# Four graph layers, transform first, with adjacency blocks as the stationary operand

**Profiler page.** The page is one execution under the profiler, slowest core; times in us unless marked ns, Lnnn a source line. Parts: engine busy times, 40 slices in busy tenths (PEclk is TensorE's granted clock), DMA queues, the critical chain, the costliest instruction groups (busy, mean ns, idle before and its releaser), DMA issues. The chain is left out here.

```text
span 1806.4 us, 54177 instructions
## 1 busy us (share of the span) xinstructions
PE 1375.2 (76%) x24310; PEld 1140.7 (63%) x24310; DVE 1158.6 (64%) x1477; ACT 885.8 (49%) x1469; POOL 24.0 (1%) x36
## 2 busy tenths in 40 slices
PE   0467777289595666279994389999997899999993
PEld 0256667245344323244454389999997899999993
DVE  1789999601305543850016798887979988788782
ACT  0269888311202100320011367788785778888881
POOL 1300000000000000000000000000000000000000
PEclk9968888689798799689997699999999999999996
DMA  0349898665283596128850222233231222323221
GB/s 23 100 128 279 269 276 272 201 215 185 103 301 119 234 369 238 55 83 302 297 172 1 83 61 86 59 91 91 62 87 42 83 55 89 91 62 91 62 62 43
DMA packets 159482, 249.26 MB, mean 138 GB/s; under 512 B 15040, under 2 KB 130237, under 8 KB 159242
## 3 DMA queue, kind: packets, MB, share of 16 engines
q1 hardware_dynamic: 158826, 244.87, 41.6%
q0 software_dynamic: 416, 0.85, 0.2%
HBM read 182.04 MB, written 63.65 MB: 136 GB/s over the span
## 5 line engine op out<-in xcount | busy, mean ns | idle before, releaser
L1680 PE MATMUL fPN<-VAL,MA 128*128 128x66 bf16 x15000 | 670.8, 196 | 37.2 <-DVE MA L1581 35.3
L1506 ACT ACTIVATE MA<-AROW,UP 128x640 bf16<-128x640 f32 x750 | 563.6, 821 | 153.2 <-PE fPN L1684 148.2
L1680 PEld LDWEIGHTS fPN<-VAL,MA 128*128 128x128 f16 x15000 | 579.2, 99 | 45.2 <-DVE MA L1581 35.0
L1684 PE MATMUL fPN<-VAL,fAC 128*128 128x132 bf16 (+1 forms) x3750 | 440.6, 227 | 0.7 <-issue 0.7
L1102 PE MATMUL PA<-AB,HS 128*128 128x512 f16 x1750 | 353.8, 364 | 59.4 <-DVE AB L945 39.8
L1581 DVE TENSOR_TENSOR MA<-MA,fAC 128x2560 f16<-128x2560 bf16 x250 | 371.1, 1484 | 28.1 <-DMA fAC<-adj_sd_f 10.0
L1102 PEld LDWEIGHTS PA<-AB,HS 128*128 (+1 forms) x1750 | 162.6, 100 | 250.6 <-issue 61.1
L1684 PEld LDWEIGHTS fPN<-VAL,fAC 128*128 128x128 f16 x3750 | 252.7, 99 | 0.0
L1033 ACT ACTIVATE AG<-PA,SC 128x512 f32<-128x512 f32 (+1 forms) x16 | 8.4, 609 | 389.2 <-PE PZ L1114 389.2
L959 DVE TENSOR_SCALAR AG<-PA,SC 128x512 f32<-128x512 f32 x12 | 8.3, 744 | 277.8 <-PE PZ L1114 277.8
L540 ACT ACTIVATE SG<-PW 128x400 f16<-128x400 f32 x400 | 168.5, 546 | 32.7 <-PE PW L466 32.7
(11 more groups left out here) (223 smaller groups left out, 927.9 us busy)
## 6 DMA issues: line engine op xcount, KB each, us to landing
AB<-adj_sd_f SPq DMA_DIRECT2D x100, 800.0 KB, 4.4
adj_ds_f<-SDS SPq DMA_DIRECT2D x25, 800.0 KB, 8.7
AB<-adj_ds_f SPq DMA_DIRECT2D x25, 800.0 KB, 8.1
AB<-adj_t_f SPq DMA_DIRECT2D x25, 800.0 KB, 4.4
fAC<-adj_sd_f SPq DMA_DIRECT2D x125, 160.0 KB, 2.2
fAC<-adj_ds_f SPq DMA_DIRECT2D x125, 160.0 KB, 2.2
adj_sd_f<-SG SPq DMA_DIRECT2D x12, 1600.0 KB, 7.6
adj_t_f<-SG SPq DMA_DIRECT2D x12, 1600.0 KB, 13.4
```

Source lines behind the costliest of these rows:

```text
L1506: ins = nc.scalar.activation(MA[:, k % SLOTS, h, :].bitcast(BF16), AROW[:, n % 2, h, :], ACT.Relu, bias=UP[:, w, h, k:k + 1], scale=LIFT)
L1680: nc.tensor.matmul(PN[:, bank, h * 2 * CH1:(h + 1) * 2 * CH1].rearrange("p (i n) -> p i n", i=2), MA[:, slot, h, here], pair, start=False, ...
L1684: ins = nc.tensor.matmul(PN[:, bank, 2 * SIDE:2 * SIDE + wide], AC[:, slot, here], VAL[part][:, at, SIDE:SIDE + wide], start=False, stop=F ...
```

**Starting point.**

- median of 3 runs: 1824.39 us (1821.6 to 1825.49)
- the profiled execution's own time, and its span: 1808.23 us, 1806.4 us
- mean granted clock of TensorE: 0.906
- busy in the span: PE, PEld, DVE, ACT: 1375.2, 1140.7, 1158.6, 885.8 us
- L1102, all passes of the four layers: x1750: 353.8 us busy
- L945, the sum of the two adjacency rows: x25: 45.4 us busy, 63.5 us idle before, for the DMA of AB
- graph attention, L1680 and L1684: x18750: 670.8 and 440.6 us busy (they overlap)

**Reference program.**

```python
h = relu(layernorm(x))                                   # 3125 x 128, fp32
h1 = relu(h @ W_self1 + (sum_sd(h) / deg) @ W_neigh1 + b1)
x = x + (h1 @ W_self2 + (sum_sd(h1) / deg) @ W_neigh2 + b2)
h = relu(layernorm(x))
o = leaky(h @ W_self.T + leaky((sum_sd+ds(h) / deg_all) @ W_neigh.T))
x = x + o / norm(o)
h = relu(layernorm(x))
x = x + relu(sum_sd(h @ W_ctrl.T + b_ctrl) + sum_t0(h @ (W_data - W_ctrl).T + b_data - b_ctrl) + h @ W_own.T + b_own)
...                                                      # then two graph attentions over relu(layernorm(x))
```

**Patch.**

- The four layers become one block. Each layer first multiplies H by its own and its neighbour weights side by side (`map_to`), adds the bias, and splits the neighbour part into two fp16 parts (`lay_out`). A unit is two tiles, in the last layer one.
- In a pass a 128 x 128 block of the adjacency is stationary and 128 columns of the split summand move, once for each part: 1,250 matmuls where there were 350. The sums stand untransposed in seven banks.
- Behind a pass VectorE drains the first three banks and ScalarE the last four, with the scale and the degree in one factor (RS). The rest of the layer and the next normalisation go by quads (four tiles) and are woven into the next pass, as are the transposes and weight products of the tiles to come.
- The scales no longer come from the data but from bounds on the weights. They are computed once, behind the adjacency, and multiplied into the weights.
- The loads of the edge lists, of 127 partitions each, are split at partition 112.

```diff
+LOADS = ((0, 112), (112, P - 1))
...
-                sp.dma_start(dsts[0:P - 1, :], a["dst"][0:body].rearrange("(p q) -> p q", q=EPP)).then_inc(s["dsts"], 16)
+                for lo, up in LOADS:
+                    sp.dma_start(dsts[lo:up, :], a["dst"][lo * EPP:up * EPP].rearrange("(p q) -> p q", q=EPP)).then_inc(s["dsts"], 16)
...
                 for to, name in ((srcs, "src"), (typs, "edge_type_2")):
-                    sp.dma_start(to[0:P - 1, :], a[name][0:body].rearrange("(p q) -> p q", q=EPP)).then_inc(s["inputs"], 16)
+                    for lo, up in LOADS:
+                        sp.dma_start(to[lo:up, :], a[name][lo * EPP:up * EPP].rearrange("(p q) -> p q", q=EPP)).then_inc(s["inputs"], 16)
...
+                nc.vector.tensor_tensor(SQ[:, :, :], W[:, 0:9, :], W[:, 0:9, :], ALU.mult).then_inc(s["scales"], 1)
...
+                step(nc.vector.tensor_scalar(SC[:, :, 1], spans[:, :], 1.0 / 8192.0, None, ALU.mult))
+                step(nc.vector.reciprocal(SC[:, :, 0], SC[:, :, 1]))
+                for l, i in enumerate((1, 3, 5)):
+                    nc.vector.tensor_scalar(W[:, i, :], W[:, i, :], SC[:, l, 0:1], None, ALU.mult)
...
+                    def drain(l):
+                        dve.wait_ge(passed, l)
+                        for g in range(BY_VECTOR):
+                            nc.vector.tensor_tensor(quad(T1, g), bank_of(g).rearrange("p (t d) -> p t d", d=D), inner(RS[:, l - 1, quad_cols(g)], D), ALU.mult).then_inc(drained_v, 1)
...
+                    def outputs(l, g):
+                        t1, t2, x = quad(T1, g), quad(T2, g), quad(X, g)
+                        drained(l + 1, g)
+                        if l == RELU:
+                            nc.vector.tensor_tensor(t2, t1, own(l, g), ALU.add).then_inc(summed, 1)
+                            return
+                        if l == SAGE:
+                            step(nc.vector.tensor_tensor(t2, t1, own(l, g), ALU.add))
+                            step(nc.vector.tensor_tensor(x, x, t2, ALU.add))
+                            return
+                        step(nc.vector.scalar_tensor_tensor(out=t2, in0=t1, scalar=SLOPE, in1=t1, op0=ALU.mult, op1=ALU.max))
+                        step(nc.vector.tensor_tensor(t1, t2, own(l, g), ALU.add))
+                        nc.vector.scalar_tensor_tensor(out=t2, in0=t1, scalar=SLOPE, in1=t1, op0=ALU.mult, op1=ALU.max).then_inc(leaked, 1)
+                        dve.wait_ge(rooted, 2 * g + 1)
+                        step(nc.vector.reduce_sum(nrm[:, quad_cols(g)], t1, axis=AX.X))
+                        nc.vector.tensor_scalar(nrm[:, quad_cols(g)], nrm[:, quad_cols(g)], EPS_NORM * EPS_NORM, None, ALU.max).then_inc(leaked, 1)
+                        dve.wait_ge(rooted, 2 * g + 2)
+                        step(nc.vector.reciprocal(nrm[:, quad_cols(g)], nrm[:, quad_cols(g)]))
+                        step(nc.vector.tensor_tensor(t1, t2, inner(nrm[:, quad_cols(g)], D), ALU.mult))
+                        step(nc.vector.tensor_tensor(x, x, t1, ALU.add))
+                    def centre(l, g):
+                        if l:
+                            outputs(l - 1, g)
+                        if l == SAGE:
+                            return
+                        step(nc.vector.reduce_sum(mu[:, quad_cols(g)], quad(X, g), axis=AX.X))
+                        step(nc.vector.tensor_scalar(mu[:, quad_cols(g)], mu[:, quad_cols(g)], -1.0 / D, None, ALU.mult))
+                        nc.vector.tensor_tensor(quad(T1, g), quad(X, g), inner(mu[:, quad_cols(g)], D), ALU.add).then_inc(centred, 1)
+                    def normed_quads(l, g):
+                        return (l - (l > SAGE)) * QUADS + g
+                    def normalize(l, g):
+                        if l == SAGE:
+                            return
+                        dve.wait_ge(squared, normed_quads(l, g) + 1)
+                        nc.vector.reduce_sum(var[:, quad_cols(g)], quad(T2, g), axis=AX.X).then_inc(vars_, 1)
+                        dve.wait_ge(deviation, normed_quads(l, g) + 1)
+                        step(nc.vector.reciprocal(std[:, quad_cols(g)], std[:, quad_cols(g)]))
+                        nc.vector.scalar_tensor_tensor(out=quad(H, g), in0=quad(T1, g), scalar=0.0, in1=inner(std[:, quad_cols(g)], D),
+                                                       op0=ALU.max, op1=ALU.mult).then_inc(ready_h, 1)
+                    def lay_out(l, unit):
+                        if unit is None:
+                            return
+                        u, tiles = unit
+                        at = slice(tiles[0], tiles[-1] + 1)
+                        n, wide = len(tiles), WIDTH[l]
+                        if l != NORMED:
+                            dve.wait_ge(mapped, u + 1)
+                            got = PZ[:, 0:n * wide].rearrange("p (t j d) -> p t j d", t=n, d=D)
+                            if l == TYPED:
+                                nc.vector.tensor_tensor(WH[:, at, :, :], got, B[:, 2:5, :].unsqueeze(1), ALU.add).then_inc(laid_out, 1)
                             else:
...
+                                nc.vector.tensor_tensor(WH[:, at, 0:2, :], got, BB[:, l, :, :].unsqueeze(1).to_broadcast([P, n, 2, D]), ALU.add).then_inc(laid_out, 1)
+                        ys = slice(SUMMED[l][0], SUMMED[l][-1] + 1)
+                        dve.wait_ge(split_hi, u + 1)
+                        nc.vector.tensor_tensor(HL[1][:, at, ys, :], WH[:, at, ys, :], HL[0][:, at, ys, :], ALU.subtract).then_inc(split_lo, 1)
+                    def add(k):
+                        if k < NT:
+                            i, (_, _, _, _, due) = [(i, turn) for i, turn in enumerate(turns(m)) if turn[0] == NORMED][k]
+                            dve.wait_ge(loaded[i % SLOTS], due)
+                            pair = halves(i % SLOTS)
+                            nc.vector.tensor_tensor(pair[:, 0, :], pair[:, 0, :], pair[:, 1, :], ALU.add).then_inc(paired, 1)
+                    for l in range(LAYERS):
+                        pairs = m.fast and l == NORMED
+                        if l:
+                            drain(l)
+                        centre(l, 0)
+                        normalize(l, 0)
+                        for unit in first_units(l):
+                            lay_out(l, unit)
+                        if pairs:
+                            add(0)
+                        centre(l, 1)
+                        for k in range(NT):
+                            if pairs:
+                                add(k + 1)
+                            lay_out(l, unit_at(l, k + 2))
+                            if k % QUAD == 0 and k // QUAD + 1 < QUADS:
+                                normalize(l, k // QUAD + 1)
+                            if k % QUAD == 2 and k // QUAD + 2 < QUADS:
+                                centre(l, k // QUAD + 2)
+                    dve.wait_ge(passed, LAYERS)
+                    for g in range(QUADS):
+                        nc.vector.scalar_tensor_tensor(out=quad(T2, g), in0=bank_of(g).rearrange("p (t d) -> p t d", d=D), scalar=SC[:, TYPED, 1:2], in1=own(TYPED, g),
...
+                def drain(l):
+                    act.wait_ge(passed, l)
+                    for g in range(BY_VECTOR, QUADS):
+                        for i, t in enumerate(tiles_of(g)):
+                            ins = nc.scalar.activation(T1[:, t, :], PA[:, g, i * D:(i + 1) * D], ACT.Copy, scale=RS[:, l - 1, t:t + 1])
+                        ins.then_inc(drained_a, 1)
...
+                def lay_out(l, unit):
+                    if unit is None:
+                        return
+                    u, tiles = unit
+                    at = slice(tiles[0], tiles[-1] + 1)
+                    n, wide = len(tiles), WIDTH[l]
+                    act.wait_ge(turned, u + 1)
+                    nc.scalar.activation(HTU[:, u % 2, 0:n * P], PZ[:, 0:n * P], ACT.Copy).then_inc(moved, 1)
+                    if l == NORMED:
+                        act.wait_ge(mapped, u + 1)
+                        nc.scalar.activation(WH[:, at, 0:2, :], PZ[:, 0:n * wide].rearrange("p (t j d) -> p t j d", t=n, d=D), ACT.Copy).then_inc(laid_out, 1)
+                    act.wait_ge(laid_out, u + 1)
+                    ys = slice(SUMMED[l][0], SUMMED[l][-1] + 1)
+                    nc.scalar.activation(HL[0][:, at, ys, :], WH[:, at, ys, :], ACT.Copy).then_inc(split_hi, 1)
...
+                def turn(l, unit):
+                    if unit is None:
+                        return
+                    u, tiles = unit
+                    pe.wait_ge(ready_h, quads_to(l, tiles[-1]))
+                    if u:
+                        pe.wait_ge(laid_out, u)
+                    for i, t in enumerate(tiles):
+                        ins = nc.tensor.transpose(PZ[:, i * P:(i + 1) * P], H[:, t, :], ident[:, :])
+                    ins.then_inc(turned, 1)
+                def map_to(l, unit):
+                    if unit is None:
```

(175 more changed lines are left out.)

404 lines of the change are left out of this document (100 added, 304 removed).

**After the run.** The edit saved 4.3% of the run time.

The changed kernel takes 1744.49 us (median of 4 runs, 1740.78 to 1751.74) where the kernel before took 1822.99 us (median of 4): a ratio of 0.957, 95% interval 0.954 to 0.961. It is faster by 78.5 us. The forecast was 119 us; the time lies at the upper edge of the range given, 1745 us.

What follows compares the result with a forecast made beforehand. TensorE was taken to set a pass's pace, waiting between passes for VectorE and ScalarE. The layers were to end at 863 us instead of 948, 85 us off, 35 more from the loads: 1,705 us, range 1,665 to 1,745.

Steps and rivals of the forecast that it cites:

- Loads: Edge lists ahead of the layers: loads of 127 partitions, once split, should be there by 15 us, 35 us off the path.
- Changeovers: Between passes: only the drain and the chain of one quad remain, 11 to 17 us each, 42 us for all three.
- Weight loads hidden: In the passes: 1,250 matmuls of 128 columns hide their weight loads, 53 ns apiece, 67 us a pass.
- pace: TensorE in a pass: 53 ns per matmul, 67 us; with transposes and weight products, layers one and two need 80 us each.
- The rival: In five passes, weight loads of about 25 ns don't hide: 155 us more, about 1,860 us; chance of slower 0.06.
- The forecast's row: Profile row before the change: 13 matmuls in 0.90 us, less 0.26 us for one, gave 53 ns apiece.
- Third layer: Pass of layer three: stays with its transfers of two rows per step, 115 us.
- Last layer: Two passes of the last layer: 100 and 67 us, with VectorE's long chain of the layer before in the first.
- First pass and tail: Start of the first pass: unmoved at 368 us but for the loads; behind the last pass, a tail of 11 us.

**Why the prediction was right in its direction and too high in its gain.**

The measured 78.5 us have two causes. The split edge loads, put alone into the kernel before, took it from 1824.9 to 1785.7 us, 39 us. The rest, some 40 us by difference, comes from the new layers, which were not run alone. In the two traces they take 132 us less between the passes (173.8 us for three changeovers before, 41.8 us after) and 20 us less ahead of the first and behind the last pass, and 102 us more inside the passes: 50 us less. The attention behind them was 19 us longer in the profiled execution. The gain stayed below the forecast mainly because the two passes of the last layer took 42 us more than they were given.

- **Loads: right.** The split loads of the edge lists were to save 35 us; the last product over the edges ended 36.7 us earlier, and the kernel with the loads alone gained 39 us. Loads of 127 partitions moved 25 to 26 GB/s; cut at partition 112, the lists came in at 200 GB/s. The Trainium skill says the same in "DMA: Bandwidth & Descriptors", section "Why a DMA increments its semaphore by 16 and not by 1": a DMA is shared among as many engines, up to 16, as divide its outer dimension, so 127 partitions get one engine. The traces agree: the 16 engines were busy for 0.06 of the time before, and for 0.68 of it after.
- **Changeovers: right.** Between two passes, 11 to 17 us and 42 us in all were forecast for the drain by both engines and the chain of the first quad; 9.0, 14.3 and 18.5 us were measured. Only the first two tiles still need their weight products ahead of the pass.
- **Weight loads hidden: right; pace a little short.** Each matmul of 128 columns was to hide its weight load, at 53 ns apiece, 67 us a pass. The rival, a load of 25 ns that shows behind 128 columns, would have made a pass of 98 us. In the pass without weight products 724 matmuls, each with its own load, took 40.59 us: 56.1 ns. That is 4 us more for the 1,250 matmuls of a pass (layers 1 and 2, with the transposes and weight products between: 84.4 and 85.4 us, forecast 80). The forecast's row held nearly this pace: 13 such matmuls took 0.90 us, but from it 0.26 us were taken off for one of them, which by itself takes 0.22 us in that trace; with 0.22 the same row gives 57 ns. For back-to-back matmuls at the full clock, the Trainium skill has about 2.5 ns on top of the 53.3 ns of 128 columns in "TensorE: Matmul & The Clock Gate", section "Wait — 56ns, not 53.3ns?"; the trace agrees, with 56.1 ns.
- **Third layer: right.** Its pass stays with the transfers, two adjacency rows for each step: 113.8 us, forecast 115. VectorE waited 34 us in it for rows, and TensorE 25 us for VectorE's sums of them.
- **Last layer: the step that failed.** Its two passes were put at 100 and 67 us, "with VectorE's long chain of the layer before in its first pass"; they took 209.0 us. The 100 us leave some 14 us for that chain, beside 67 us of matmuls and 19 us of transposes and weight products. 124 of the 724 matmuls that follow the last weight product belong to the first pass, which so ended at about 785.0 us: 137.4 us, and 71.6 for the second. The chain (the rest of the third layer and the centring, for four tiles at a time) was seen, but counted as VectorE's work, which fits: VectorE was busy for 63 of 131 us. What counts is that it is one unbroken stretch of 7.3 us on VectorE and ScalarE, and that ScalarE's copy of the next transposed tile stands behind it. TensorE wants that copy 26 matmuls, 1.6 us, after the transpose, and has one PSUM bank (PZ) for the transpose and the products. The chains stop TensorE six times (35.1 us), and behind the longer stops the granted clock is 0.50. Without stops, 23 steps of 3.61 us and 2 of 2.8 us make 88.6 us; 137.4 - 88.6 - 35.1 = 13.7 us are left, nearly all of them in steps that ran at the half clock, and 1.4 us of these at the start of the pass, behind the changeover and not behind a chain. So the chain cost some 47 us, not 14. With the chain cut into three parts in three steps the kernel took 1724.4 us, the stops of 6.7 us became two of 1.5 and 1.8 us, and the stretch from the pass's start to the last weight product went from 130.4 to 106.3 us. With ScalarE's copy alone put ahead of the chain it took 1735.5 us: TensorE then waited 4.4 us at a time for VectorE's next operation on the same tile. So the chain is the cause, and ScalarE's order alone is not. The cut chain took away 24 of these; the rest is read from the trace alone. A second bank for the products, or both cures together, were not tried.
- **First pass and tail: too cautious.** The first pass was to begin unmoved but for the loads; it began 9.7 us sooner, as the first quad's chain replaces the whole normalisation and the scale bounds cost less than it saves. The forecast's own terms, 10 us more for the bounds and 12 us for the first quad where 34 were needed, make 12 us less; the sum left them out. Behind the last pass 10.2 us went, 4 us were forecast (15 us to 11).

Together, by the two traces: last layer 42 us over, the other passes 8.6 over (84.4 + 85.4 + 113.8 against 275), changeovers as forecast, loads 1.7, first pass 9.7 and tail 6 us better. That is 33 us short of the forecast gain; 41 us were measured by the medians. The 8 us that remain are not attributed: single executions of one kernel differ by more than that.

One place where executions differ is the projections at the start of the attention. They took 22.5 us at the full clock in the profiled execution of the kernel before (976.7 to 999.2 us), 42.2 us at half in that of the changed kernel (891.0 to 933.2 us), and the half clock again in the kernel before with the split loads alone. 300 products that kept TensorE busy ahead of them did not help: the clock fell within a microsecond of their start. Why one execution keeps it is open.

**What to carry to other kernels.**

When the work of one stage is woven into another engine's stream, count the longest unbroken piece against the time that this engine's order leaves for it, not only the sum of the work: here a chain of 7.3 us stood ahead of a copy that TensorE wanted 1.6 us after its transpose, and TensorE stopped for 6.7 us, though the engine that does most of the chain was half idle. Cut such chains into parts, on both engines alike, and count what still stands ahead of the copy: parts of some 2.2 us on VectorE and 0.6 us on ScalarE left stops of 1.5 to 1.8 us. When a short copy is named as what an engine waits for, ask what stands ahead of it and what comes behind it: here moving the copy alone turned 6.7 us of waiting into 4.4 us on the next operation.

**What the runs showed of the hardware that was not expected.**

- Behind each of the four stops of 6.67 us TensorE ran at a granted clock of 0.50: 24 matmuls took 2.77 us, against 1.50 us. Behind the stop of 2.78 us, and behind those of 1.5 to 1.8 us with the chain cut, it was 1.00, and they took 1.50 us.
- The same projections, which TensorE ran without gaps, had a granted clock of 1.00 in one execution and 0.50 in five others that were profiled, but for their first microsecond, whether TensorE had been idle for 22 or 27 us ahead of them or busy with added products for 18.5 us.
